# Four graph layers on one core: late chunks cross the layer's end, chunk windows narrow, DVE steps are grouped

## The chip, the cores and the metric

One core of a Trainium2 chip runs the whole kernel. The metric is device time in microseconds, from the execution's start to its end; lower is better.

## The reference

There are 6250 nodes with 256 features and 106,250 edges, sorted by destination (two directions of 50,000 random edges and one loop at each node). Four graph convolutions run one after the other, and two layer norms with a residual.

```python
def sage_conv(h, src, dst, Wl, bl, Wr):
    agg = segment_sum(h[src], dst)                  # sum over incoming edges
    mean = agg / maximum(deg, 1)[:, None]
    return mean @ Wl.T + bl + h @ Wr.T

h  = relu(layernorm(x) * gamma + beta)
x1 = layernorm(x + sage_conv(h, ...))               # layer 0
h  = relu(sage_conv(x1, ...))                       # layer 1
h  = relu(sage_conv(h, ...))                        # layer 2
out = layernorm(x1 + sage_conv(h, ...))             # layer 3
```

## The kernel before

**Tiles.** Nodes are handled in 49 tiles of 128. Features are kept as two float16 parts, in SBUF (`hp`) and, as rows of 1 KB, in HBM (`h_dram`, one per layer).

**Two ways to sum over edges.** For the first 30 tiles the edge counts are made into a dense matrix A, in 15 strips of 256 destination nodes each. A strip is built once, in layer 0, from one-hot columns (`count` on PE, `keep` on ACT, `hot` on DVE), written to HBM (3.1 MB a strip) and loaded again in each later layer. `aggregate` runs over the 49 source tiles of a strip, four matmuls of 256 columns each. For the other 19 tiles (10 units of two tiles, the last of one) POOL gathers the source rows of 128 edges at a time into `msg`, a ring of 20 slots; such a chunk is added by `add_chunk` on PE with four matmuls against a one-hot matrix of destinations (`hot_dst`, made by DVE for four chunks at a time), 64 columns wide from `CHUNK_BASE` on. There are 341 chunks a layer. A chunk's edges must lie in its window; the program counts them at the start, and where one lies outside, all engines take a general path that goes through the edges tile by tile.

**The order is a table of steps.** A step is one source tile of one strip: 49 a strip, 735 a layer, and all engines walk the same list. At a step PE does a projection if one is due (`project`: 12 matmuls, six with the neighbours' sums and six with the node's own features turned by DMA), then the chunks due, then the tile of the strip, then counts in layer 0. `GATHER_FROM` and `GATHER_PACE` say at which step of the layer each chunk stands: from step 30 on, every 2.05 steps, so the last at step 726 of 735. `plan_jobs` makes a `Job` of each tile's projection: a strip's two tiles 5 and 17 steps behind the strip, units at 29 and 41 steps, and at the layer's end `CLOSING`: the last strip's tiles at 4 and 10 and the last unit's tile 48 at 16 steps behind the end (5, 15 and 25 in the layers with a norm; in layer 0 all unit tiles are done earlier).

**After a projection.** Three steps behind it DVE begins `finish`: neighbours, own, then in layers 0 and 3 residual, statistics, variance, (ACT's root), deviation and normed, and, but for layer 3, two parts of the new features. They stand one a step in DVE's list, so steps that make hot columns can stand between. SP then stores the tile's row of `h_dram`, 7 steps behind a projection (14 with a norm).

**What waits for what.** The first gather of a layer needs all 49 stores of the layer before:

```python
pool.wait_ge(self.h_out, 16 * (NT // PT + NT * layer))
for c in range(CH):
    wait(pool, self.chunk_done, m - MSG + 1)     # a slot of the ring is free
```

The first strip of a layer takes the source tiles in the order in which they were finished, so it starts while the last tiles are still being projected. Sums of a unit are taken out of PSUM by ACT (`unit_sums`) and DVE (`unit_rest`), of a strip by `strip_sums` and `strip_rest`.

## Time and profile before

| | |
|---|---|
| median of 3 runs | 2106.98 us (2106.58 to 2111.24) |
| profiled execution | 2107.83 us, its span 2106.1 us |
| PE busy in the span | 1846.9 us, 88% |
| POOL busy | 1357.1 us, 64% |
| DVE busy | 923.0 us, 44% |
| mean granted TensorE clock | 0.945 of full speed |

The span is what lies between the first and the last instruction. Matmuls overlap in the busy times, since each is listed with its whole passage; the distance from start to start is what one costs. A gather on POOL is listed with the time that its issue takes, not with its landing. Line numbers are those of the kernel before.

### The profile page before, as it was taken

The numbers are of one execution on the slowest core, as the hardware profiler recorded it, in microseconds if no ns is written. First come the engines' busy times: TensorE is split into PE (matmuls) and PEld (weight loads), VectorE is DVE, ScalarE is ACT, GpSimd is POOL, SyncE is SP. The second block draws the span as 40 slices with busy tenths as digits, with TensorE's granted clock in tenths as the row PEclk, the third lists the DMA queues.
The fourth block names the chain that finished last, engine by engine and source line by source line (L and its number), as shares of the span: only waits on it lengthen the run. The fifth ranks groups of instructions, "written<-read, shape, count | busy, mean of one in ns | idle before, by whom it ended". The sixth has DMA issues, their size and how long they took to land.

```text
span 2106.1 us, 49582 instructions
## 1 busy us (share of the span) xinstructions
PE 1846.9 (88%) x20584; PEld 1639.5 (78%) x20584; DVE 923.0 (44%) x2430; ACT 363.8 (17%) x774; POOL 1357.1 (64%) x1406
## 2 busy tenths in 40 slices
PE   1012999999999989999999989999999899999997
PEld 1001999988898878898888878888898698988886
DVE  6886678777777512222222212222232233333334
ACT  3222545544454100000000000000000000000000
POOL 3403776767674077777777377777775577777773
PEclk8555999999999999999999999999999999999999
DMA  3523778797978368998888389999896498999983
GB/s 136 184 70 86 238 226 249 235 235 234 238 233 214 123 208 243 249 246 224 247 248 204 90 244 247 224 246 257 239 238 154 158 251 228 267 260 264 237 267 101
DMA packets 271756, 449.80 MB, mean 214 GB/s; under 512 B 162608, under 2 KB 219056, under 8 KB 264368
## 3 DMA queue, kind: packets, MB, share of 16 engines
q1 hardware_dynamic: 204784, 264.61, 40.0%
q0 software_dynamic: 66752, 182.02, 36.6%
q8 instruction: 168, 2.75, 0.6%
q14 instruction: 52, 0.43, 0.1%
HBM read 331.89 MB, written 88.83 MB: 200 GB/s over the span
## 4 chain that ended last, share of the span: by engine, by line
PE 69%; DMA 17%; POOL 2%; issue 1%; DVE 1%; ACT 1%; SPq 0%; DVEq 0%; ACTq 0%
PE f_ps_agg L1074 49%; DMA f_msg<-h_dram,chunk_src 14%; PE f_ps_proj L1035 10%; PE f_ps_gather L1053 7%; PE f_ps_build L1014 4%; DMA f_res<-in_x_dram 2%; POOL f_msg L1148 2%; ACT f_a L1105 0%; DMA f_deg_n<-f_deg_dram 0%; DMA f_deg_dram<-deg 0%; SPq L1345 0%; DMA h_dram<-hp 0%; DVE f_y L1227 0%; DVE f_y L1220 0%; DVE f_y L1214 0%
## 5 line engine op out<-in xcount | busy, mean ns | idle before, releaser
L1148 POOL DMA_INDIRECT f_msg<-h_dram,chunk_src x1364 | 1315.0, 964 | 661.9 <-issue 349.4
L1074 PE MATMUL f_ps_agg<-f_a,hp 128*128 128x256 f16 x11760 | 1533.3, 274 | 0.6 <-ACT f_a L1105 0.6
L1074 PEld LDWEIGHTS f_ps_agg<-f_a,hp 128*128 128x128 f16 x11760 | 1058.0, 98 | 105.3 <-ACT f_a L1105 1.0
L1053 PE MATMUL f_ps_gather<-f_hot_dst,f_msg 128*128 128x64 f16 x5456 | 386.2, 193 | 64.0 <-DMA f_msg<-h_dram,chunk_src 62.6
L1053 PEld LDWEIGHTS f_ps_gather<-f_hot_dst,f_msg 128*128 128x128 f16 x5456 | 340.1, 97 | 108.2 <-issue 79.3
L1214 DVE SCALAR_TENSOR_TENSOR f_y<-f_ps_proj,f_c_sum,vec 128x256 f32<-128x256 f32 x196 | 94.6, 482 | 623.1 <-PE f_ps_proj L1035 607.8
L1105 ACT ACTIVATE f_a<-f_ps_build 128x392 f16<-128x392 f32 x480 | 236.9, 497 | 274.7 <-PE f_ps_build L1014 254.8
L1014 PE MATMUL f_ps_build<-f_hot_key,f_hot_lo 128*128 128x196 f16 x960 | 197.5, 257 | 26.6 <-DVE f_hot_lo L1169 22.8
L1112 ACT ACTIVATE f_sums_t<-f_ps_agg 128x512 f16<-128x512 f32 x60 | 35.8, 597 | 844.6 <-PE f_ps_agg L1074 836.4
L1035 PE MATMUL f_ps_proj<-f_w,f_root_t 128*128 128x256 f16 x1176 | 163.4, 276 | 0.3 <-DMA f_root_t<-hp 0.2
L1169 DVE TENSOR_TENSOR f_hot_key<-iota,key_t 128x784 f16<-128x784 f16 x240 | 134.5, 560 | 58.7 <-PE f_ps_build L1014 55.6
L1188 DVE SCALAR_TENSOR_TENSOR f_sums_t<-f_ps_agg,f_sums_t 128x512 f16<-128x512 f32 x60 | 41.5, 691 | 270.4 <-ACT f_sums_t L1112 253.8
L1014 PEld LDWEIGHTS f_ps_build<-f_hot_key,f_hot_lo 128*128 128x128 f16 x960 | 92.2, 99 | 51.3 <-DVE f_hot_lo L1169 19.7
L1035 PEld LDWEIGHTS f_ps_proj<-f_w,f_root_t 128*128 128x128 f16 x1176 | 116.3, 99 | 15.9 <-DMA f_root_t<-hp 1.2
L1035 PE MATMUL f_ps_proj<-f_w,f_sums_t 128*128 128x256 f16 x720 | 101.3, 278 | 2.7 <-DVE f_sums_t L1188 1.5
L1169 DVE TENSOR_TENSOR f_hot_lo<-iota,lo_t 128x512 f16<-128x512 f16 x240 | 100.5, 419 | 0.0
L1181 DVE TENSOR_TENSOR f_hot_dst<-iota,chunk_dst 128x256 f16<-128x256 f16 x344 | 94.7, 281 | 8.1 <-PE f_ps_gather L1053 8.1
L1220 DVE SCALAR_TENSOR_TENSOR f_y<-f_ps_proj,c_root,f_y 128x256 f32<-128x256 f32 x196 | 94.7, 483 | 6.2
L1035 PEld LDWEIGHTS f_ps_proj<-f_w,f_sums_t 128*128 128x128 f16 x720 | 71.3, 100 | 12.4 <-issue 1.8
L1134 ACT ACTIVATE f_dev<-f_mv,eps 128x1 f32<-128x1 f32 x98 | 28.4, 290 | 295.0 <-DVE f_mv L1236 278.3
L440 PE MATMUL w_ps<-ident,w_chunk_src 128*128 128x128 f32 x3 | 0.9, 439 | 77.4 <-DVE w_chunk_dst L495 77.4
L1195 DVE SCALAR_TENSOR_TENSOR f_sums_g<-f_ps_gather,f_sums_g 128x512 f16<-128x512 f32 (+1 forms) x40 | 26.5, 663 | 87.3 <-ACT f_sums_g L1120 73.0
(113 smaller groups left out, 665.8 us busy)
## 6 DMA issues: line engine op xcount, KB each, us to landing
f_a<-f_a_dram SPq DMA_DIRECT2D x39, 3136.0 KB
f_a_dram<-f_a SPq DMA_DIRECT2D x15, 3136.0 KB
f_msg<-h_dram,chunk_src POOLq DMA_INDIRECT x1364
h_dram<-hp SPq DMA_DIRECT2D x147, 128.0 KB
f_root_t<-hp SPq DMA_TRANSPOSE x784
hp<-in_x_dram SPq DMA_DIRECT2D x7, 896.0 KB, 5.7
h_dram<-hp SPq DMA_DIRECT2D x7, 896.0 KB
f_res<-in_x_dram SPq DMA_DIRECT2D x49, 128.0 KB
```

Of the source, the lines that this page charges most:

```text
L1014: nc.tensor.matmul(self.ps_build[:, g // 2 % 2, (g % 2) * KW:(g % 2 + 1) * KW], self.hot_lo[:, batch % RING, g % HB // IN, :, g % IN], sel ...
L1035: done = nc.tensor.matmul(self.ps_proj[:, side, :], own[:, part, k, :], self.w[:, job.layer % 2, w_part, side, k, :], start=(i == 0 and k ...
L1053: done = nc.tensor.matmul(self.ps_gather[:, unit % 2, k, base:base + CW], self.msg[:, m % MSG, part * D + k * P:part * D + (k + 1) * P], s ...
L1074: done = nc.tensor.matmul(self.ps_agg[:, b, k, :], self.hp[:, layer % 2, tile, part, k * P:(k + 1) * P], self.a_sb[:, slot, tile, :], star ...
L1105: nc.scalar.activation(self.a_sb[:, s % 2, :, 2 * GD * j:2 * GD * (j + 1)], self.ps_build[:, j % 2, 0:2 * KW].rearrange("p (d h) -> p h d" ...
L1112: nc.scalar.activation(self.sums_t[:, 0], self.ps_agg[:, q % 2], ACT.Copy, scale=SCALE_SUMS).then_inc(self.sums_hi, 1)
L1148: pool.indirect_dma_start(out=self.msg[:, m % MSG, :], out_offset=None, in_=self.h_dram[layer], in_offset=bass.IndirectOffsetOnAxis(ap=sh. ...
L1169: nc.vector.tensor_tensor(hot_t[:, batch % RING], sh.iota[:, 0:width, :].unsqueeze(1).to_broadcast([P, HB // IN, width, IN]), keys.unsquee ...
L1181: nc.vector.tensor_tensor(self.hot_dst[:, batch % HD], sh.iota[:, 0:CW, :].unsqueeze(1).to_broadcast([P, HB // IN, CW, IN]), places.unsque ...
L1188: nc.vector.scalar_tensor_tensor(out=self.sums_t[:, 1], in0=self.ps_agg[:, q % 2], scalar=SCALE_SUMS, in1=self.sums_t[:, 0], op0=ALU.mult, ...
L1214: nc.vector.scalar_tensor_tensor(out=y, in0=self.ps_proj[:, 0, :], scalar=self.c_sum[:, layer, i:i + 1], in1=vec[:, layer, :], op0=ALU.mul ...
L1220: nc.vector.scalar_tensor_tensor(out=y, in0=self.ps_proj[:, 1, :], scalar=self.c_root[:, layer:layer + 1], in1=y, op0=ALU.mult, op1=ALU.ad ...
```

## The change

- **Chunks across the layer's end.** Chunks of layers 1 to 3 start at step 46 and stand 2.09 steps apart, so the last stands at step 756, 21 steps into the first strip of the next layer (or behind the end, in layer 3). In layer 0 the pace goes from 2.0 to 1.95 (last at 669, before 686). At the layer's end come the last strip's tiles at 5 and 13 steps behind it (4 and 11 in layer 0) and unit tiles 47 and 48 at 21 and 27. `UNIT_OUT` puts a unit's sums behind its last chunk and the projections of the unit ahead of it.
- **Narrower windows.** A chunk's window is as wide as the drift of a random destination count from its mean asks, 26 to 54 columns in most units and 56 at the end of the last, instead of 64, the same for the four chunks of a batch. Their sum over 341 chunks makes a mean of 41.9. The plan that comes with the inputs has a fourth row, the width, which the count of edges inside compares with.
- **Grouped DVE steps.** In layers 1 to 3, and for the last strip of layer 0, the steps of `finish` stand together: both y steps, then residual to variance, then deviation and normed, then both parts. SP's stores and ACT's roots stand earlier accordingly.

PE at the end of layer 1 and in the first strip of layer 2. Before, from the last chunk on (`f_ps_gather`; `f_ps_agg` x4 is one tile, `f_ps_proj` is a projection):

```order
L1053 MATMUL f_ps_gather<-f_hot_dst,f_msg 128x64 x4
L1074 MATMUL f_ps_agg<-f_a,hp 128x256 x4
L1035 MATMUL f_ps_proj<-f_w,f_sums_g 128x256 x6
L1035 MATMUL f_ps_proj<-f_w,f_root_t 128x256 x6
L1074 MATMUL f_ps_agg<-f_a,hp 128x256 x48
L1035 MATMUL f_ps_proj<-f_w,f_sums_t 128x256 x6
L1035 MATMUL f_ps_proj<-f_w,f_root_t 128x256 x6
L1074 MATMUL f_ps_agg<-f_a,hp 128x256 x24
L1035 MATMUL f_ps_proj<-f_w,f_sums_t 128x256 x6
L1035 MATMUL f_ps_proj<-f_w,f_root_t 128x256 x6
L1074 MATMUL f_ps_agg<-f_a,hp 128x256 x24
L1035 MATMUL f_ps_proj<-f_w,f_sums_g 128x256 x6
```

The same place now, the last two chunks of layer 1 and the first of layer 2:

```order
L1090 MATMUL f_ps_gather<-f_hot_dst,f_msg 128x56 x4
L1111 MATMUL f_ps_agg<-f_a,hp 128x256 x8
L1072 MATMUL f_ps_proj<-f_w,f_sums_g 128x256 x6
L1072 MATMUL f_ps_proj<-f_w,f_root_t 128x256 x6
L1090 MATMUL f_ps_gather<-f_hot_dst,f_msg 128x56 x4
L1111 MATMUL f_ps_agg<-f_a,hp 128x256 x24
L1072 MATMUL f_ps_proj<-f_w,f_sums_g 128x256 x6
L1072 MATMUL f_ps_proj<-f_w,f_root_t 128x256 x6
L1111 MATMUL f_ps_agg<-f_a,hp 128x256 x76
L1090 MATMUL f_ps_gather<-f_hot_dst,f_msg 128x26 x4
```

From the last chunk to the last projection there were 25 tiles and three projections; there are six tiles now, and 19 tiles from there to the next layer's first chunk.

PE at the end of layer 3, where no further strip follows. Before, from the last chunk to the last projection's start:

```order
L1053 MATMUL f_ps_gather<-f_hot_dst,f_msg 128x64 x4
L1074 MATMUL f_ps_agg<-f_a,hp 128x256 x4
L1035 MATMUL f_ps_proj<-f_w,f_sums_g 128x256 x6
L1035 MATMUL f_ps_proj<-f_w,f_root_t 128x256 x6
L1074 MATMUL f_ps_agg<-f_a,hp 128x256 x32
L1035 MATMUL f_ps_proj<-f_w,f_sums_t 128x256 x6
L1035 MATMUL f_ps_proj<-f_w,f_root_t 128x256 x6
L1035 MATMUL f_ps_proj<-f_w,f_sums_t 128x256 x6
L1035 MATMUL f_ps_proj<-f_w,f_root_t 128x256 x6
L1035 MATMUL f_ps_proj<-f_w,f_sums_g 128x256 x6
```

And now, from the strip's end on:

```order
L1090 MATMUL f_ps_gather<-f_hot_dst,f_msg 128x56 x4
L1072 MATMUL f_ps_proj<-f_w,f_sums_t 128x256 x6
L1072 MATMUL f_ps_proj<-f_w,f_root_t 128x256 x6
L1090 MATMUL f_ps_gather<-f_hot_dst,f_msg 128x56 x12
L1072 MATMUL f_ps_proj<-f_w,f_sums_t 128x256 x6
L1072 MATMUL f_ps_proj<-f_w,f_root_t 128x256 x6
L1090 MATMUL f_ps_gather<-f_hot_dst,f_msg 128x56 x16
L1072 MATMUL f_ps_proj<-f_w,f_sums_g 128x256 x6
L1072 MATMUL f_ps_proj<-f_w,f_root_t 128x256 x6
L1090 MATMUL f_ps_gather<-f_hot_dst,f_msg 128x56 x4
L1072 MATMUL f_ps_proj<-f_w,f_sums_g 128x256 x6
L1072 MATMUL f_ps_proj<-f_w,f_root_t 128x256 x6
```

Three projections stood behind the last tile of the strip; four stand there now, with the last chunks between them (two more of 32 columns stand just ahead).

DVE at the end of layer 1. Before, the steps of the last tile, tile 48 (both y steps, then the two parts of `hp`):

```order
L1214 SCALAR_TENSOR_TENSOR f_y<-f_ps_proj,f_c_sum,vec 128x256
L1220 SCALAR_TENSOR_TENSOR f_y<-f_ps_proj,c_root,f_y 128x256
L1253 TENSOR_SCALAR hp<-f_y 128x256
L1181 TENSOR_TENSOR f_hot_dst<-iota,chunk_dst 128x256
L1258 SCALAR_TENSOR_TENSOR hp<-f_y,hp 128x256
L1181 TENSOR_TENSOR f_hot_dst<-iota,chunk_dst 128x256 x3
```

Now, the last unit's rest (`f_sums_g`), then tiles 47 and 48:

```order
L1233 SCALAR_TENSOR_TENSOR f_sums_g<-f_ps_gather,f_sums_g 128x2x128
L1252 SCALAR_TENSOR_TENSOR f_y<-f_ps_proj,f_c_sum,vec 128x256
L1258 SCALAR_TENSOR_TENSOR f_y<-f_ps_proj,c_root,f_y 128x256
L1291 TENSOR_SCALAR hp<-f_y 128x256
L1296 SCALAR_TENSOR_TENSOR hp<-f_y,hp 128x256
L1252 SCALAR_TENSOR_TENSOR f_y<-f_ps_proj,f_c_sum,vec 128x256
L1258 SCALAR_TENSOR_TENSOR f_y<-f_ps_proj,c_root,f_y 128x256
L1291 TENSOR_SCALAR hp<-f_y 128x256
L1296 SCALAR_TENSOR_TENSOR hp<-f_y,hp 128x256
L1219 TENSOR_TENSOR f_hot_dst<-iota,chunk_dst 128x2x52
```

The unit's rest stands ahead of the steps of tile 47, whose projection is ahead of the last chunk on PE, and the hot columns of the next layer stand behind both tiles.

The core of the diff:

```diff
+def reach(c):
+    p = CHUNK_UNIT[c]
+    nodes = (c + 1 - UNIT_FIRST[p]) * P * NODES / EDGES
+    if p == NU - 1 and nodes > 80:
+        return 56
+    return min(2 * int(6 + 5.5 * (16 * nodes) ** 0.5 * NODES / EDGES), CW)
+BATCH_WIDTH = [max(reach(c) for c in range(b * HB, min(CH, (b + 1) * HB))) for b in range(-(-CH // HB))]
...
-CLOSING = (4, 10, 16)
-CLOSING_NORM = (5, 15, 25)
-GATHER_FROM = (6, 30, 30, 30)
-GATHER_PACE = (2.0, 2.05, 2.05, 2.05)
+CLOSING = ((4, 11), (5, 13), (5, 13), (5, 13))
+LATE_SLOTS = (21, 27, 33, 39, 45)
+GATHER_FROM = (6, 46, 46, 46)
+GATHER_PACE = (1.95, 2.09, 2.09, 2.09)
...
+    def together(self):
+        return self.layer > 0 or (self.strip is not None and self.strip % NS == NS - 1)
+    def sqrt_lag(self):
+        return Y_LAG + (2 if self.together else 5)
+    def z_lag(self):
+        return Y_LAG + (4 if self.together else 9)
+    def h_lag(self):
+        return Y_LAG + ((5 if self.together else 11) if self.norm else 2)
...
-        slots.append(end + closing[2])
+        slots += [end + lag for lag in LATE_SLOTS]
         for p, tiles in enumerate(UNIT_TILES):
-            ready = chunk_step(layer, UNIT_FIRST[p] + UNIT_CHUNKS[p] - 1) + 6
+            out = max(chunk_step(layer, UNIT_FIRST[p] + UNIT_CHUNKS[p] - 1), jobs[-1].project_at if p else 0) + 1
+            UNIT_OUT[out] = layer * NU + p
+            ready = out + 4
...
-                        self.ps_gather[:, unit % 2, k, base:base + CW],
+                        self.ps_gather[:, unit % 2, k, base:base + width],
...
-                        self.hot_dst[:, batch % HD, c % HB // IN, :, c % IN],
+                        self.hot_dst[:, batch % HD, c % HB // IN, 0:width, c % IN],
...
+            if job.together:
+                steps = [begin, spread, None, scaled] if norm else [begin]
+                return steps + ([pieces] if layer < LAYERS - 1 else [])
+            return [neighbours, own, residual, statistics, variance, None, None, deviation, normed,
+                    first_part, second_part]
```

## Rows read from the trace of the kernel before

**Rows 1.** The page's chain by engine, and its chunk weight loads: busy, mean ns.
```profile
PE 69%; DMA 17%; POOL 2%; issue 1%; DVE 1%; ACT 1%; SPq 0%; DVEq 0%; ACTq 0%
...
L1053 PEld LDWEIGHTS f_ps_gather<-f_hot_dst,f_msg 128*128 128x128 f16 x5456 | 340.1, 97 | 108.2 <-issue 79.3
```

**Rows 2.** Stages, layers 0 to 3: length; PE, PEld, DVE, ACT, POOL busy; clock; DMA.
```profile
209.00:729.00 520.00, 515.53 (x5850) 468.63 (x5851) 375.68 (x1036) 245.20 (x523) 320.63 (x321) 1.00 0.79 225
735.20:1164.00 428.80, 406.22 (x4597) 360.34 (x4596) 106.96 (x281) 13.73 (x23) 325.20 (x341) 0.98 0.84 232
1192.30:1620.50 428.20, 407.36 (x4636) 361.82 (x4634) 106.13 (x281) 13.73 (x23) 324.57 (x341) 0.99 0.86 232
1646.80:2075.50 428.70, 407.94 (x4597) 361.29 (x4595) 142.39 (x456) 25.79 (x67) 325.03 (x341) 0.98 0.90 244
```

**Rows 3.** Groups by line on POOL, 1192 to 1621 (layer 2): idle before, by releaser.
```profile
L1148 POOL DMA_INDIRECT f_msg<-h_dram,chunk_src x341 | 324.6, 952 | 131.9 <-issue 73.1 <-PE f_ps_gather L1053 30.5 <-DMA h_dram<-hp 28.3
```

**Rows 4.** The chain in order of time, within layer 1: start, us, what.
```profile
1010.38 0.87 PE f_ps_agg L1074 x8
1011.25 0.12 PE f_ps_gather L1053 x4
...
1021.17 1.31 PE f_ps_proj L1035 x12
...
1057.50 10.61 DMA f_msg<-h_dram,chunk_src
```

**Rows 5.** Timeline from layer 1's last gather to layer 2's first: start, us, what, idle before.
```profile
1163.07 0.95 POOL L1148 DMA_INDIRECT f_msg<-h_dram,chunk_src  x1 [0.30 <-issue]
...
1171.96 0.28 PE L1053 MATMUL f_ps_gather<-f_hot_dst,f_msg 128*128 128x64 f16 x4
...
1186.93 0.82 PE L1035 MATMUL f_ps_proj<-f_w,f_sums_g 128*128 128x256 f16 x6
...
1188.51 0.48 DVE L1214 SCALAR_TENSOR_TENSOR f_y<-f_ps_proj,f_c_sum,vec 128x256 f32<-128x256 f32 x1 [2.14 <-PE f_ps_proj L1035]
...
1189.96 0.42 DVE L1258 SCALAR_TENSOR_TENSOR hp<-f_y,hp 128x256 f16<-128x256 f32 x1
...
1192.35 0.94 POOL L1148 DMA_INDIRECT f_msg<-h_dram,chunk_src  x1 [28.33 <-DMA h_dram<-hp]
```

**Rows 6.** Timeline: layer 2's last gather and chunk, layer 3's first gather.
```profile
1619.53 0.95 POOL L1148 DMA_INDIRECT f_msg<-h_dram,chunk_src  x1 [0.30 <-PE f_ps_gather L1053]
...
1626.49 0.28 PE L1053 MATMUL f_ps_gather<-f_hot_dst,f_msg 128*128 128x64 f16 x4
...
1646.88 0.94 POOL L1148 DMA_INDIRECT f_msg<-h_dram,chunk_src  x1 [26.40 <-DMA h_dram<-hp]
```

**Rows 7.** Timeline: layer 0's last projection (tile 29) to layer 1's first chunk.
```profile
727.49 0.82 PE L1035 MATMUL f_ps_proj<-f_w,f_sums_t 128*128 128x256 f16 x6
...
729.07 0.48 DVE L1214 SCALAR_TENSOR_TENSOR f_y<-f_ps_proj,f_c_sum,vec 128x256 f32<-128x256 f32 x1 [1.58 <-PE f_ps_proj L1035]
...
735.21 0.94 POOL L1148 DMA_INDIRECT f_msg<-h_dram,chunk_src  x1 [68.61 <-DMA h_dram<-hp]
...
738.46 0.28 PE L1053 MATMUL f_ps_gather<-f_hot_dst,f_msg 128*128 128x64 f16 x4 [2.94 <-DMA f_msg<-h_dram,chunk_src]
```

**Rows 8.** Timeline: layer 3 from its last gather on.
```profile
2074.55 0.95 POOL L1148 DMA_INDIRECT f_msg<-h_dram,chunk_src  x1 [0.30 <-issue]
...
2084.77 0.28 PE L1053 MATMUL f_ps_gather<-f_hot_dst,f_msg 128*128 128x64 f16 x4
...
2090.33 0.60 ACT L1112 ACTIVATE f_sums_t<-f_ps_agg 128x512 f16<-128x512 f32 x1 [3.05 <-PE f_ps_agg L1074]
...
2093.41 0.48 DVE L1214 SCALAR_TENSOR_TENSOR f_y<-f_ps_proj,f_c_sum,vec 128x256 f32<-128x256 f32 x1 [1.24 <-PE f_ps_proj L1035]
...
2098.74 1.02 PE L1035 MATMUL f_ps_proj<-f_w,f_root_t 128*128 128x256 f16 x6 [0.16 <-DMA f_root_t<-hp]
...
2099.97 0.48 DVE L1214 SCALAR_TENSOR_TENSOR f_y<-f_ps_proj,f_c_sum,vec 128x256 f32<-128x256 f32 x1
```

More of the change, by code:

```diff
@@ L45 @@
 W_BATCH = 4
-HB = 4
 IN = 2
@@ L870, in plan_jobs @@
         end = (layer + 1) * LAYER_STEPS
-        closing = CLOSING_NORM if layer in NORM_LAYERS else CLOSING
         slots = []
@@ L918 @@
         BATCHES_AT.setdefault(max(chunk_step(layer, b * HB) - HOT_LEAD, 0), []).append((layer, b))
-assert all(chunk_step(layer, CH - 1) < (layer + 1) * LAYER_STEPS for layer in range(LAYERS))
 def groups_at(h):
@@ L1128, in scalar @@
                 strip_sums(q - 1)
-            if step - 1 in UNIT_ENDS:
-                unit_sums(UNIT_ENDS[step - 1])
-            job = job_at(step - SQRT_LAG)
-            if job and job.norm:
+            if step in UNIT_OUT:
+                unit_sums(UNIT_OUT[step])
+            job = ROOT_STEP.get(step)
+            if job:
                 act.wait_ge(self.var_done, job.m + 1)
@@ L1357, in sync @@
                              ).then_inc(self.res_in[job.m % RES], 16)
-            job = job_at(step - Y_LAG - 9)
-            if job and job.norm:
+            job = Z_STEP.get(step)
+            if job:
                 sp.wait_ge(self.z_done, job.m + 1)
@@ L1362, in sync @@
                              ).then_inc(self.z_out[job.m % RES], 16)
-            for lag, norm in ((Y_LAG + 11, True), (Y_LAG + 4, False)):
-                job = job_at(step - lag)
-                if job and job.norm == norm and job.layer < LAYERS - 1:
-                    sp.wait_ge(self.piece_done, job.n + 1)
-                    sp.dma_start(rows(self.h_dram[job.layer + 1], job.tile),
-                                 self.hp[:, (job.layer + 1) % 2, job.tile].rearrange("p c d -> p (c d)")
-                                 ).then_inc(self.h_out, 16)
+            job = H_STEP.get(step)
+            if job:
+                sp.wait_ge(self.piece_done, job.n + 1)
+                sp.dma_start(rows(self.h_dram[job.layer + 1], job.tile),
+                             self.hp[:, (job.layer + 1) % 2, job.tile].rearrange("p c d -> p (c d)")
+                             ).then_inc(self.h_out, 16)
         for b in range(RES):
```

71 lines of the change are left out of this document (46 added, 25 removed).

## The prediction

> **What bounds the kernel now.** The page comes first, and it misleads: the chain that ended last is 69% PE [rows 1], so one would look for less PE work. The busy times by stage correct that. In the stage of layer 0 PE is busy 515.53 of 520 us; in the gather stages of layers 1, 2 and 3 it is busy 406 to 408 of some 428, while POOL does 341 gathers in each, in 428.8, 428.2 and 428.7 us [rows 2]. So ask what POOL waits for there: in layer 2 it is busy 324.6 us, and its idle time is 73.1 and 30.5 us, which is 0.30 between one gather and the next whatever ends it, and one piece of 28.3 us that a store of h ends [rows 3]. POOL goes at a fixed 1.257 us a gather and stops once a layer. From the first gather's start to the last one's it is 735.21 to 1163.07, 1192.35 to 1619.53, 1646.88 to 2074.55, so 427.9, 427.2 and 427.7 us [rows 5 to 8]. The span is then one line along POOL: 735.2 + 427.9 + 29.3 + 427.2 + 27.3 + 427.7 + 31.5 = 2106.1. The pieces that a change can move are the 735.2 of the start and layer 0, the two turns of 29.3 and 27.3, and the tail of 31.5 behind the last gather.
>
> PE against that: one tile of an aggregation (four matmuls) takes 0.437 (eight take 0.87), a chunk 0.12, a projection 1.31 [rows 4]. A layer is 735 x 0.437 + 341 x 0.12 + 49 x 1.31 = 321 + 41 + 64 = 426 us, against a period of 457 (735.21 to 1192.35). PE has 31 us to spare in each of the later layers and waits them out on gathers, whose landing takes up to 10.6 us while a strip of A is loaded [rows 4]. In layer 0, with the counts on top, PE is the bound.
>
> **What a turn is made of.** In layer 1 the last gather starts at 1163.07 and PE adds it at 1171.96: a lag of 8.9 (7.0 in layer 2, 10.2 in layer 3) [rows 5, 6, 8]. Then 20.4 us pass until 1192.35: nine tiles to the strip's end, sixteen tiles of the next strip and four projections in between, as the plan puts tile 48 at 16 behind the end; its projection starts at 1186.93, DVE takes it up at 1188.51 (1.58 later), is done at 1190.38 (1.87), and the store lands and POOL wakes 1.97 later [rows 5].
>
> **The two turns.** After the change the last chunk stands 21 tiles behind the layer's end, and only six tiles and tile 48's projection follow it. From the add: 0.12 + 6 x 0.437 = 2.74 to the projection, + 1.58 + 1.87 + 1.97 = 8.2 us in place of 20.4. DVE must put the unit's rest and tile 47's two y steps ahead of that projection: 0.1 + ACT 0.4 + 0.4 + 1.0, some 2.1 us, which the six tiles hide; were they short, the excess would be added. SP's store waits for the pieces alone: the next transposes are issued two steps behind it. The lag grows a little: from 9 ahead of the end to 21 behind it PE has 30 tiles, 14 chunks and four projections, 13.1 + 1.7 + 5.2 = 20.0 us, while POOL does 14.4 gathers in 18.1; against that one projection fewer stands ahead of this stretch (1.3). I take + 0.6, so 9.5 and 7.6. The turns become 17.7 and 15.8, where 29.3 and 27.3 stand: **- 23.1**. Between, nothing is lost: after the store PE is near tile 37 of the new strip, reaches the first chunk (tile 46) 4 us after the first gather starts, and an undisturbed gather takes 3.25 (735.21 to 738.46 [rows 7]). The ring of 20 slots covers 25 us, so POOL does not stop there either; in layer 1 PE comes 9 us after the first gather, still within the ring.
>
> **The tail.** The strip's end now comes while eleven gathers are still out: 13.8 us before the last one's start, plus the lag of 10.2, plus two tiles and a chunk (1.0), is 2.6 before the last start. From the strip's end (ACT's sums at 2090.33) it is 3.1 us to the first DVE step at 2093.41, and then one job each 3.28 ((2099.97 - 2093.41) / 2); the last one, with its store, takes 6.13 to the end of the span [rows 8]. There were three jobs behind the strip; there are four now, with the last unit's rest (0.4) in between: - 2.6 + 3.1 + 3 x 3.28 + 0.4 + 6.1 = 16.8. One thing is dearer: six matmuls at 2098.74 take 1.02 where 0.82 is the rule [rows 5, 8], so PE, mostly idle there, is about to lose its clock; one projection at half of it adds 1.3. So 18.1 to 18.3 in place of 31.5: **- 13.2**. The grouping of DVE's steps adds nothing to a chain in which each step waits for the one before; it takes away the hot-column steps that could stand in between.
>
> **Layer 0.** Tile 29 is projected at 11, not 15: four tiles, 1.75, and a hot-column step no longer cuts into its chain (0.2). DVE is free just in time (its chain for tile 28 ends with the new projection's result), so **- 1.9** of 735.2 [rows 7]. The narrower chunks are the unknown. A pass of 256 columns costs 109 ns and one of 64 29 ns, so 0.417 ns a column and 2.5 fixed [rows 4]. The new widths are 26 to 56, mean 41.9. If the columns go on paying, that is 9.2 ns x 4 x 341 = 12.6 us in layer 0; if nothing below 64 columns is faster, 0. No row here is narrower than 64. I take **- 5**, below the middle: the saving must also get past DVE, busy 376 of 520 us there, in a fixed order [rows 2]. The Trainium skill (TensorE: Matmul & The Clock Gate, "Wait — 56ns, not 53.3ns?") gives the same slope and fixed part, and the 64-column row agrees with it, but says that matmuls never start less than about 25 ns apart however few the columns. By that rule the saving would be 4.2 ns x 1364, an estimate of 5.7 us, and most of the narrowing would be without effect. In layers 1 to 3 the narrowing gives PE 0 to 12.6 us more to spare and the time nothing, since POOL sets it: priced at nothing, and covered by POOL's 427 us. The new plan row and a compare with a tile in place of a number are one DVE step of 384 columns, under 0.5 us. The other paces (1.95, 2.09) move chunks but add none.
>
> **Sum.** - 23.1 - 13.2 - 1.9 - 5 = - 43.2 on a span of 2106.1. The profiled execution took 2107.83, so 2064.6; the median of the runs, 2106.98, lies 0.85 below that execution, which makes it 2063.8, rounded to **2064 us**, 2.0% faster. About 0.3% (6 us) is what a measurement here tells from no change.
>
> **The rivals.**
> First, **the lag eats part of it**: a last load of A keeps PE the full 11.6 us (a landing of 10.6 and the issue) behind POOL up to the last chunk, and the narrow chunks give nothing. For it: between two loads PE gains only a microsecond or two on POOL. Against: the lags of 7.0 to 10.2 at the same place. The turns are then 19.8 each (- 17.0), the tail 19.6 (- 11.9), layer 0 gives 1.9: - 31, so 2076; with the store also held up by a few us, 2080.
> Second, **all columns pay**: 12.6 in layer 0, and in the later layers PE follows POOL more closely, 1.5 us less lag at the two turns and the tail: - 43.2 - 7.6 - 4.5 = - 55, so 2052.
> Third, slower: **the weight loads come into the open**. Each takes 97 ns by itself [rows 1] and hides behind matmuls today. If a pass of 26 to 56 columns can no longer cover the load for the next, PE pays up to 97 in place of 29 ns: 68 x 1364 = 93 us a layer. Layer 0 pays all of it, the later ones what is over PE's slack (period after the change 445, work 426, so 19 us): 93 + 3 x 74 = 315, so about 2380. It decides from 19 us / 1364 = 14 ns a matmul on, and the time is above the old one from about 20 ns. Against it: at 64 columns the four pairs already run at 29 ns each, well under 97.
> Fourth, **POOL gets slower**: a gather's issue takes 0.999 us in layer 0, where DVE is busy 72% of the time, and 0.953 in the later layers at 25 to 33% [rows 2]. If DVE's grouped steps brought that figure to the later layers, 46 ns x 1023 = 47 us would give all of it back: 2111, no change. Against it: DVE's work there is the same or less. The Trainium skill (SBUF — State Buffer, "SBUF: two separate sides") has the mechanism: POOL cannot write descriptors while certain DVE steps hold the port they share. The two figures in layer 0 and later agree in direction; which steps hold it, no row here shows.
> Fifth, that it doesn't do what it says: an edge outside its narrower window sends all engines to the general path, which goes through 831 edge tiles a layer one by one, many times the present time. Counted on the reference's edges, the nearest is 7 columns inside its window.
>
> **How the numbers follow.** Forecast 0.70 (its own range 2057 to 2071), the lag 0.15, the columns 0.09, POOL 0.03, weight loads or the general path 0.03. The range 2050 to 2080 takes in the forecast, the lag with the late store and most of the columns' case. Faster by over 0.3% is the first three, 0.94; within it POOL's, 0.03; slower 0.03.
>
> **What would show it.** POOL's idle time ended by a store of h: 16 to 18 us at the turns out of layers 1 and 2, in place of 28.3 and 26.4; 427 us of gathers in each layer unchanged; the first gather of layer 1 near 728; 18 us from the last gather to the end. The spacing of four chunk matmuls shows what the columns do. The prediction is wrong if gathers come at more than 1.27 us, if POOL stops within a layer, or if another step than the last unit's projection releases it.

## The result, and the profile after

The changed kernel takes 2072.27 us (median of 5 runs, 2070.49 to 2082.4); its ratio to the kernel before is 0.984, with a 95% interval of 0.9814 to 0.9867. So it is 1.6% faster where 2.0% was forecast, and 8 us above the 2064 forecast: inside the range, but 1 us above the forecast's own range of 2057 to 2071, and 4 below the 2076 of the first rival. The profiled execution (span 2080.7 us) is the longest of the five. The same kernel was therefore profiled once more in the first experiment; that execution has a span of 2067.6. Both are read here; 11.8 of the 13.1 us between them lie in the gathers of layer 3 and the tail. First POOL's line in layer 2 of the first execution (answers to [rows 3]: busy and mean ns | idle time before, by what ended it):

```profile
L1185 POOL DMA_INDIRECT f_msg<-h_dram,chunk_src x341 | 325.4, 954 | 121.4 <-issue 71.9 <-PE f_ps_gather L1090 31.7 <-DMA h_dram<-hp 17.8
```

A gather takes what it took (954 ns, 952 before). The one piece ended by a store of h fell from 28.3 to 17.8 us. The stages of layers 1 to 3 from first to last gather (as [rows 2]) show PE with 404.8 to 412.7 us of work in 428 to 432:

```profile
729.60:1157.80 428.20, 412.26 (x4753) 366.64 (x4751) 107.30 (x288) 14.28 (x24) 324.58 (x341) 0.99 0.85 233
1175.60:1604.60 429.00, 412.66 (x4722) 365.84 (x4721) 108.63 (x291) 14.28 (x24) 325.37 (x341) 0.98 0.84 232
1621.10:2053.20 432.10, 404.84 (x4578) 357.56 (x4577) 142.54 (x456) 26.41 (x67) 323.75 (x341) 0.96 0.89 242
```

The span is again one line along POOL. Each piece is the distance between starts of gathers, the tail from the last of them to the end:

| piece, us | before | forecast | after, span 2080.7 | after, span 2067.6 |
|---|---|---|---|---|
| first gather of layer 1 | 735.2 | 728.3 | 729.6 | 729.8 |
| gathers of layers 1, 2, 3 | 427.9, 427.2, 427.7 | same | 427.3, 428.0, 431.2 | 427.4, 427.6, 427.7 |
| turn out of layer 1 | 29.3 | 17.7 | 18.7 | 17.5 |
| turn out of layer 2 | 27.3 | 15.8 | 17.5 | 17.5 |
| tail | 31.5 | 18.3 | 28.4 | 20.1 |

The timeline of the turn out of layer 1 in the first execution (start, us, engine; as [rows 5]):

```profile
1156.91 0.94 POOL L1185 DMA_INDIRECT f_msg<-h_dram,chunk_src  x1 [0.30 <-issue]
...
1167.56 0.27 PE L1090 MATMUL f_ps_gather<-f_hot_dst,f_msg 128*128 128x56 f16 x4
...
1170.28 0.82 PE L1072 MATMUL f_ps_proj<-f_w,f_sums_g 128*128 128x256 f16 x6
...
1171.86 0.48 DVE L1252 SCALAR_TENSOR_TENSOR f_y<-f_ps_proj,f_c_sum,vec 128x256 f32<-128x256 f32 x1 [1.46 <-PE f_ps_proj L1072]
...
1173.23 0.42 DVE L1296 SCALAR_TENSOR_TENSOR hp<-f_y,hp 128x256 f16<-128x256 f32 x1
...
1175.62 0.95 POOL L1185 DMA_INDIRECT f_msg<-h_dram,chunk_src  x1 [17.77 <-DMA h_dram<-hp]
```

From the add of the last chunk to POOL's restart it is 8.06 us, where 20.4 stood before. The lag ahead of it, from the last gather's start to its add, is 10.65 us (9.5 at both turns of the second execution, with 8.07 and 8.08 behind it).

Layer 3 and the tail are where the two executions part. In the first (as [rows 8]):

```profile
1990.87 1.46 PE L1072 MATMUL f_ps_proj<-f_w,f_root_t 128*128 128x256 f16 x6 [5.76 <-DMA f_root_t<-hp]
...
1993.61 0.94 POOL L1185 DMA_INDIRECT f_msg<-h_dram,chunk_src  x1 [4.06 <-PE f_ps_gather L1090]
...
2052.29 0.95 POOL L1185 DMA_INDIRECT f_msg<-h_dram,chunk_src  x1 [0.30 <-issue]
...
2060.42 0.60 ACT L1149 ACTIVATE f_sums_t<-f_ps_agg 128x512 f16<-128x512 f32 x1 [1.25 <-PE f_ps_agg L1111]
```

PE stood 5.76 us for a tile's transposed features, POOL's ring filled and it waited 4.06 us for a slot, and the strip's end came 8.1 us behind the last gather's start.

### The profile page after: what moved, and what is told of

It is laid out like the page before. It is cut to its first block, busy times and chain, and to the rows that moved or that the text cites. A ratio compares the mean times of both kernels' runs of the same rounds, so it can differ in the third digit from the quotient of the medians.

```text
span 2080.7 us, 49582 instructions
## 1 busy us (share of the span) xinstructions
PE 1821.6 (88%) x20584; PEld 1614.6 (78%) x20584; DVE 916.7 (44%) x2430; ACT 364.8 (18%) x774; POOL 1361.3 (65%) x1406
## 4 chain that ended last, share of the span: by engine, by line
PE 66%; DMA 16%; SPq 5%; issue 1%; POOL 1%; DVE 1%; ACT 1%; DVEq 0%
PE f_ps_agg L1111 48%; PE f_ps_proj L1072 9%; DMA f_msg<-h_dram,chunk_src 9%; PE f_ps_gather L1090 5%; DMA f_root_t<-hp 4%; SPq L1399 4%; PE f_ps_build L1051 4%; DMA f_res<-in_x_dram 1%; POOL f_msg L1185 1%; DMA f_res<-f_x_dram 1%; ACT f_a L1142 1%; DMA f_deg_dram<-deg 0%; DMA f_deg_n<-f_deg_dram 0%; SPq L1410 0%; SPq L1420 0%
## 5 line engine op out<-in xcount | busy, mean ns | idle before, releaser
L1111 PE MATMUL f_ps_agg<-f_a,hp 128*128 128x256 f16 x11760 | 1514.1, 273 | 0.6 <-ACT f_a L1142 0.6
L1111 PEld LDWEIGHTS f_ps_agg<-f_a,hp 128*128 128x128 f16 x11760 | 1046.0, 97 | 109.8 <-ACT f_a L1142 1.0
L1090 PEld LDWEIGHTS f_ps_gather<-f_hot_dst,f_msg 128*128 128x128 f16 x5456 | 330.5, 97 | 76.9 <-issue 48.5
L1090 PE MATMUL f_ps_gather<-f_hot_dst,f_msg 128*128 128x26 f16 (+8 forms) x5456 | 353.8, 182 | 40.3 <-DMA f_msg<-h_dram,chunk_src 40.1
L1072 PEld LDWEIGHTS f_ps_proj<-f_w,f_root_t 128*128 128x128 f16 x1176 | 116.5, 100 | 36.0 <-DMA f_root_t<-hp 20.6
L1051 PEld LDWEIGHTS f_ps_build<-f_hot_key,f_hot_lo 128*128 128x128 f16 x960 | 92.0, 99 | 53.6 <-DVE f_hot_lo L1206 20.3
L1219 DVE TENSOR_TENSOR f_hot_dst<-iota,chunk_dst 128x104 f16<-128x104 f16 (+9 forms) x344 | 77.1, 237 | 20.0 <-PE f_ps_gather L1090 19.9
L1157 ACT ACTIVATE f_sums_g<-f_ps_gather 128x512 f16<-128x512 f32 (+1 forms) x40 | 23.0, 574 | 297.2 <-PE f_ps_gather L1090 297.0
## 6 DMA issues: line engine op xcount, KB each, us to landing
f_a_dram<-f_a SPq DMA_DIRECT2D x15, 3136.0 KB, 12.4
```

The source lines that it names most:

```text
L1051: nc.tensor.matmul(self.ps_build[:, g // 2 % 2, (g % 2) * KW:(g % 2 + 1) * KW], self.hot_lo[:, batch % RING, g % HB // IN, :, g % IN], sel ...
L1072: done = nc.tensor.matmul(self.ps_proj[:, side, :], own[:, part, k, :], self.w[:, job.layer % 2, w_part, side, k, :], start=(i == 0 and k ...
L1090: done = nc.tensor.matmul(self.ps_gather[:, unit % 2, k, base:base + width], self.msg[:, m % MSG, part * D + k * P:part * D + (k + 1) * P] ...
L1111: done = nc.tensor.matmul(self.ps_agg[:, b, k, :], self.hp[:, layer % 2, tile, part, k * P:(k + 1) * P], self.a_sb[:, slot, tile, :], star ...
L1219: nc.vector.tensor_tensor(self.hot_dst[:, batch % HD, :, 0:width, :], sh.iota[:, 0:width, :].unsqueeze(1).to_broadcast([P, HB // IN, width ...
```

## The experiments

"Late store" means that SP's store of a layer-3 result stands 12 steps behind the projection, as before, and not 7. The runs without the crossing, with tile 48 later and with the last chunk or the last 48 chunks moved have the late store too; their diffs show only what else they change. Layer 3's waits are read from 1615 to 2045 us unless said otherwise.

### The same kernel again

> The changed kernel as it is, for a second profile. In the first one layer 3's gathers took 431.2 us (427.3 and 428.0 in layers 1 and 2), PE stood still for 5.8 us at 1991 us on the transposed features of one tile, and 28.4 us lay behind the last gather where 18.3 were forecast; its span of 2080.7 is the longest of five (2068.7 to 2080.7). Theory, the stall is an accident of one execution (a transfer that ran beside a load of A): span 2069 to 2073, layer 3's gathers 427.5, and 17 to 20 us behind the last of them. Rival, SP's order of issues makes the transposes late every time: the stall and a tail of 26 to 29 us come again, and it is something before the tail that varies.

2071.92 us (2069.29 to 2076.04), 0.9824 (0.9807 to 0.9841). The end of its layer 3:

```profile
2047.00 0.60 ACT L1149 ACTIVATE f_sums_t<-f_ps_agg 128x512 f16<-128x512 f32 x1 [1.25 <-PE f_ps_agg L1111]
...
2047.52 0.94 POOL L1185 DMA_INDIRECT f_msg<-h_dram,chunk_src  x1 [0.30 <-PE f_ps_gather L1090]
```

The strip's end is 0.5 us ahead of the last gather, and 20.1 us follow. The 5.76 us stall did not come back, but five shorter ones of the same kind did (8.5 us in all, rows further down; in the first execution five, 15.5 us in all). So the first execution was a bad case of something that is there in both.

### Chunk windows 64 wide again

```diff
-BATCH_WIDTH = [max(reach(c) for c in ...) ...]
+BATCH_WIDTH = [CW for b in range(-(-CH // HB))]
```

> All chunk windows 64 columns wide again, as in the kernel before; the rest of the changed kernel stays. Theory, the narrow windows give only what lies between 29 and 25 ns a matmul: layer 1's first gather comes 4 to 6 us later, layers 1 to 3 keep POOL's 427 to 428 us of gathers each and the turns, and the time is 4 to 6 us above that of the changed kernel. First rival, the columns go on paying: 12 us and more later, and the turns 1 to 2 us longer. Second rival, layer 0 is not bound by PE alone (DVE's order holds it): 0 to 2 us.

2078.65 us (2076.68 to 2082.01), 0.9851 (0.9834 to 0.9868): 6.7 us above the run beside it. The first gather of layer 1 comes at 734.97, 5.2 later; the turns are 19.7 and 19.1. Four chunk matmuls, from their start to the next tile's, with narrow windows (54 and 26 columns):

```profile
2036.28 0.27 PE L1090 MATMUL f_ps_gather<-f_hot_dst,f_msg 128*128 128x54 f16 x4
2036.38 1.03 PE L1111 MATMUL f_ps_agg<-f_a,hp 128*128 128x256 f16 x8
...
2039.65 0.25 PE L1090 MATMUL f_ps_gather<-f_hot_dst,f_msg 128*128 128x26 f16 x4
2039.75 1.03 PE L1111 MATMUL f_ps_agg<-f_a,hp 128*128 128x256 f16 x8
```

and with 64 columns:

```profile
2045.00 0.28 PE L1090 MATMUL f_ps_gather<-f_hot_dst,f_msg 128*128 128x64 f16 x4
2045.12 1.04 PE L1111 MATMUL f_ps_agg<-f_a,hp 128*128 128x256 f16 x8
```

0.10 us at 54 and at 26 columns alike, 0.12 at 64: about 25 ns a matmul at either narrow width, 30 at 64. That is the floor which the Trainium skill (TensorE: Matmul & The Clock Gate, "Wait — 56ns, not 53.3ns?") states, and the trace agrees. The theory holds for layer 0, not for the rest. The turns grew by 2.2 and 1.5 us, as its first rival had it, and all of that is the lag (11.6 and 11.0; 8.08 follow). PE's time per chunk is only part of it: from its highest value behind the last load of A to the last add, the lag falls by 0.8 and 0.7 us here and by 1.5 and 1.7 with narrow windows. The remainder is that highest value, 12.4 and 11.7 us in place of 11.0 and 11.2; it reached 12.7 with narrow windows too (in the run with tile 48 later), so it is not shown to come from the width. The gathers of layers 1 to 3 also took 1.0 to 1.7 us more each (956 to 958 ns a gather), for which no run shows a cause, and the tail was 16.3 us.

### The store of layer 3 late again

```diff
-        return Y_LAG + (4 if self.together else 9)
+        return Y_LAG + (4 if self.together and self.layer < LAYERS - 1 else 9)
```

> SP's store of the result of a layer-3 tile goes back to 12 steps behind the projection (7 in the changed kernel); DVE's steps stay grouped. SP waits at that store until the tile is normed, with the next transposes and residual loads queued behind it. Theory, this wait makes them late in layer 3: PE's long wait for transposed features near 1991 us goes, the strip's end in layer 3 comes earlier against the last gather, and the time is 3 to 8 us below that of the changed kernel run beside it. Rival, SP is not late but a transfer is slow now and then: the same time within 3 us.

2067.97 us (2066.46 to 2068.76), 0.9797 (0.978 to 0.9813). All its runs lie below all runs of the changed kernel beside it, by 4 us in the medians. What layer 3 waits for (us in total, times, longest), first in the changed kernel's second execution:

```profile
PE f_ps_proj L1072 <- DMA f_root_t<-hp: 8.5, 5, 2.5
...
DVE f_y L1265 <- DMA f_res<-f_x_dram: 40.7, 12, 5.2
```

and with the late store:

```profile
PE f_ps_gather L1090 <- DMA f_msg<-h_dram,chunk_src: 19.6, 20, 4.9
PE f_ps_proj L1072 <- DMA f_root_t<-hp: 0.4, 1, 0.4
...
DVE f_y L1265 <- DMA f_res<-f_x_dram: 18.5, 10, 3.0
```

But for 0.4 us PE waits for gathers only, as it should where POOL sets the time; the strip's end (2046.34) is 4.8 us ahead of the last gather (2051.12), and the tail is 15.5. What the early store does is seen on SP in the changed kernel's second execution, around the end of one strip:

```profile
1944.61 0.42 DVE L1265 TENSOR_TENSOR f_y<-f_y,f_res 128x256 f32<-128x256 f32 x1 [3.91 <-DMA f_res<-f_x_dram]
...
1946.72 0.34 SPq L1415 DMA_DIRECT2D out_dram<-f_res  x1
...
1953.66 6.09 SPq L1399 DMA_TRANSPOSE f_root_t<-hp  x4
...
1958.01 0.60 ACT L1149 ACTIVATE f_sums_t<-f_ps_agg 128x512 f16<-128x512 f32 x1 [1.25 <-PE f_ps_agg L1111]
...
1959.80 0.58 SPq L1415 DMA_DIRECT2D out_dram<-f_res  x1
1960.42 0.43 SPq L1370 DMA_DIRECT2D f_a<-f_a_dram  x1
1960.96 0.42 SPq L1410 DMA_DIRECT2D f_res<-f_x_dram  x1
1961.48 5.86 SPq L1399 DMA_TRANSPOSE f_root_t<-hp  x4
...
1977.79 0.83 PE L1072 MATMUL f_ps_proj<-f_w,f_root_t 128*128 128x256 f16 x6 [2.48 <-DMA f_root_t<-hp]
```

The load of A (L1370) goes out 2.41 us behind the strip's end. SP does not wait at the store just ahead of it: until 1959.75 it is still issuing transposes. It had stood from 1941.27 to 1946.72 at the store of an earlier tile, whose residual DVE got 3.91 us late, and two tiles' transposes were queued behind that store. The residual and the transposes behind the load move when it is nearly through: the load's packets run from 1961.89 to 1972.35, the residual's start at 1970.55, the transposes' take from 1971.96 to 1976.50, and PE, which needs them, goes on 19.8 us after the strip's end. Before the change layer 3's loads were issued within 0.24 us of the strip's end. In this execution six of twelve (from 1640 us on) are 0.55 to 2.41 us late, with the late store two by more than 1. The Trainium skill (DMA: Bandwidth & Descriptors, "Queues, rings and completion order") says that each DMA engine takes a ring's descriptors in order; the trace agrees, with 16.3 us from the first of these transposes' issue to their use.

### The crossing undone

```diff
-CLOSING = ((4, 11), (5, 13), (5, 13), (5, 13))
-LATE_SLOTS = (21, 27, 33, 39, 45)
-GATHER_FROM = (6, 46, 46, 46)
-GATHER_PACE = (1.95, 2.09, 2.09, 2.09)
+CLOSING = ((4, 11), (4, 10), (4, 10), (5, 15))
+LATE_SLOTS = ((), (16,), (16,), (25,))
+GATHER_FROM = (6, 30, 30, 30)
+GATHER_PACE = (1.95, 2.05, 2.05, 2.05)
```

> The late store of the run before, and the crossing undone in layers 1 to 3: chunks from step 30 on, 2.05 steps apart, the last 9 steps ahead of the end, and the closing tiles at 4, 10 and 16 steps (5, 15 and 25 in layer 3). Layer 0, narrow windows and grouping stay. Theory, the crossing is nearly all of the gain: the turns go back from 17.6 and 18.1 to 27 to 29 us, the tail behind the last gather from 15.5 to 30 to 32, so 33 to 38 us more than with the late store alone, 2101 to 2106. Rival, PE's lag behind POOL grew by as much as the crossing saves, or narrow windows and grouping carry a good part: 2085 to 2098.

2099.07 us (2094.6 to 2104.64), 0.9964 (0.9949 to 0.9979). Turns 28.8 and 28.3, tail 29.2. Against the late store's 0.9797 that is 0.0167, so the crossing is worth 35 us by the ratios, inside the theory's 33 to 38, and 31 by the medians, which come from different comparisons (2099.07 itself lies between the theory's 2101 and the rival's 2098). The profiles agree with the ratios: 11.2 and 10.1 us at the turns and 13.7 at the tail make 35.0. The rest of the change is 0.36%, 7.6 us.

### Tile 48 six steps later

```diff
-LATE_SLOTS = (21, 27, 33, 39, 45)
+LATE_SLOTS = ((21, 27), (21, 33), (21, 33), (21, 27))
```

> The late store, and the projection of the last unit's tile 48 moved from 27 to 33 steps behind the end of layers 1 and 2 (not of 3). Nothing else stands differently on PE. Theory, this projection releases POOL, and each tile ahead of it costs 0.437 us: both turns grow by 2.6 us, from 17.6 and 18.1 to 20.2 and 20.7, and the time by 5.2. Rival, PE is ahead of what releases POOL (a store, a landing, another tile): the turns stay within 1 us.

2070.67 us (2069.7 to 2074.16), 0.9831 (0.9807 to 0.9854). The turns grew to 22.3 and 20.8. Without the lag (11.3 and 9.7) that is 11.0 and 11.2 from the last add to the restart, where 8.1 stood: 2.9 and 3.1 us for six tiles, 2.6 forecast. So this projection does release POOL.

### DVE's steps one at a time

```diff
     def together(self):
-        return self.layer > 0 or (self.strip is not None and self.strip % NS == NS - 1)
+        if self.layer == 0:
+            return self.strip is not None and self.strip % NS == NS - 1
+        return self.project_at > LAYERS * LAYER_STEPS
...
-        return Y_LAG + ((5 if self.together else 11) if self.norm else 2)
+        return Y_LAG + ((5 if self.together else 11) if self.norm else 4)
...
```

> The grouping of DVE's steps undone in layers 1, 2 and 3 (one step of a tile's chain to each step of the table, as before), but for the four tiles behind the end of layer 3, which need it at their new distances; SP's store of a layer-3 result goes back with it, to 12 steps behind the projection. Crossing and narrow windows stay. Theory, grouping has no worth of its own and did harm only by the earlier store: the time is that of the changed kernel with the late store, 0.980 of the kernel before (2066 to 2070 us), PE's waits for transposed features in layer 3 are at most 1 us in all (8.5 in the changed kernel) and DVE's for residuals some 18 us (40.7). Rival, the grouped steps shorten a chain that counts: 3 us and more above that, with longer turns than 17.5 to 18.1 us.

2069.79 us (2068.97 to 2072.84), 0.982 (0.9798 to 0.9842). Layer 3 is as the theory said: a tail of 16.1 us and 0.5 us of waits for transposed features, though DVE still waits 31.3 us for residuals. The median lies in the theory's range, too. But the turns became 21.2 and 22.4 us, as the rival had it, with 11.6 and 10.5 from the last add to the restart in place of 8.07 (the profiled execution is the slowest of the four). SP's queue in the turn out of layer 1:

```profile
1162.80 7.90 SPq L1424 DMA_DIRECT2D h_dram<-hp  x3
1170.80 4.92 SPq L1403 DMA_TRANSPOSE f_root_t<-hp  x4
1175.76 1.68 SPq L1424 DMA_DIRECT2D h_dram<-hp  x1
...
1179.10 0.94 POOL L1187 DMA_INDIRECT f_msg<-h_dram,chunk_src  x1 [20.21 <-DMA h_dram<-hp]
```

DVE had the last tile ready at 1173.61, but its store, now two steps later in SP's list, stands behind four transposes of the next layer and goes out at 1175.76. So the theory was wrong that grouping has no worth: two steps later the store comes behind 4.92 us of transposes, which costs 3.5 and 2.4 us at the two turns. In layer 3 the shift of the result's store, five steps forward, costs.

### The early store issued by ACT

```diff
+            job = Z_STEP.get(step)
+            if job and job.layer == LAYERS - 1:
+                act.wait_ge(self.z_done, job.m + 1)
+                nc.scalar.dma_start(self.out[job.tile * P:(job.tile + 1) * P, :], self.res[:, job.m % RES, :]
+                                    ).then_inc(self.z_out[job.m % RES], 16)
...
-            if job:
+            if job and job.layer < LAYERS - 1:
                 sp.wait_ge(self.z_done, job.m + 1)
```

> The early store of a layer-3 result stays at 7 steps behind the projection, but ACT issues it and waits for the normed tile, so SP has no such wait in layer 3; all else as in the changed kernel. Theory, it is SP's waiting at the store, with transposes and residual loads behind it, that makes them late: waits for transposed features in layer 3 fall from 8.5 to under 1 us, those for residuals from 40.7 to 20 or less, and the time is 0.980 of the kernel before (2066 to 2070). Rival, the store's transfer itself, sent earlier beside a load of A, slows them: waits and time as in the changed kernel (0.983, 2072).

2067.09 us (2063.3 to 2071.25), 0.9802 (0.9779 to 0.9826). The median is the theory's, the waits are nearer the rival's: in layer 3 PE waits 9.8 us in six pieces for transposed features, DVE 28.6 for residuals, and the tail is 20.6, though every load of A is issued at the strip's end. But the profiled execution, 2071.25 us, is the slowest of the four and has the rival's time as well; what the three faster ones waited for is not shown. A late load is thus not needed for late transposes. That they are issued right behind one does not explain them either, since with the late store they are too (at 1960.73, behind the load at 1959.34), and PE waits 0.4 us. Undecided between the two.

### Transposes earlier

```diff
-ROOT_LEAD, Y_LAG, RES_LEAD = 20, 3, 16
+ROOT_LEAD, Y_LAG, RES_LEAD = 28, 3, 16
```

> Transposes of a tile's own features are queued on SP 28 steps ahead of its projection in place of 20; their three buffers stay. Theory, transposes that land late hold PE in layer 3: they come some 3 us earlier where a buffer is free, and the time is 2 to 6 us below that of the changed kernel. Rival, the buffers are the limit, so that SP waits at a transpose for a free one and what stands behind it (residual loads, stores of h) gets later: no change, or 2 to 10 us slower, with the two turns between the layers longer than 17.8 and 16.6 us of POOL's idle time.

2097.22 us (2096.25 to 2103.87), 0.9948 (0.9927 to 0.9968): 25 us slower. The turns hardly changed (18.8 and 17.5); 23 of the 27 us by which this execution is longer than the changed kernel's second are in layer 3. Its gathers take 439.8 us, the tail 31.2, loads of A go out up to 5.73 us behind the strip's end, and DVE waits:

```profile
DVE f_y L1265 <- DMA f_res<-f_x_dram: 83.5, 16, 9.9
```

The direction is the rival's, and residuals are late as it had it, but its price of 2 to 10 us was far too low and its sign, longer turns, is missing: the harm is in layer 3, the only one that loads both strips of A and residuals.

### Some transposes ahead of the load

```diff
+ROOT_ISSUE = {job.project_at - (30 if job.layer == LAYERS - 1 and job.project_at % STRIP_STEPS == 29
+                                and job.project_at < LAYERS * LAYER_STEPS else ROOT_LEAD): job for job in JOBS}
...
-            job = job_at(step + ROOT_LEAD)
+            job = ROOT_ISSUE.get(step)
```

> The changed kernel with the early store as it is, but in layer 3 the transposes for the tile projected 29 steps into a strip are issued 30 steps ahead of it in place of 20, and so ahead of the load of A that SP issues at a strip's start, not behind it. Theory, PE waits for these transposes because they share the queue with a load of A and land when it does, 18 to 20 us behind the strip's end, and the early store only pushes both later: PE's waits for transposed features in layer 3 fall from 8.5 us to under 1, the strip's end comes 3 us and more ahead of the last gather (0.5 in the changed kernel), and the time is that of the late store, 0.980 (2066 to 2069). Rival, the early store harms by something else (the load itself, which it delays by 2 us in half of the strips): the waits move from transposes to gathers, and the time stays at 0.983, 2071 to 2073.

2104.18 us (2101.6 to 2110.8), 0.999 (0.9979 to 1.0001): the gain is gone. PE waits for no transposes any more, as the theory said. But loads of A go out 5.7 to 9.4 us late in nine of twelve strips, and the residuals behind them are what is late now:

```profile
DVE f_y L1268 <- DMA f_res<-f_x_dram: 91.3, 13, 12.3
...
PE f_ps_gather L1093 <- DVE f_hot_dst L1222: 17.2, 5, 6.2
PE f_ps_proj L1075 <- DVE f_sums_g L1236: 13.2, 2, 7.1
```

DVE goes in order, so hot columns and unit sums queue behind a residual, PE waits for them, POOL's ring fills, and layer 3's gathers take 451.3 us. Neither expectation had this.

### Residuals ahead of the load

```diff
+RES_STEP = {job.project_at - (30 if job.layer == LAYERS - 1 and job.project_at < LAYERS * LAYER_STEPS else RES_LEAD): job
+            for job in JOBS if job.norm}
...
-            job = job_at(step + RES_LEAD)
+            job = RES_STEP.get(step)
```

> The changed kernel with the early store as it is, but in layer 3 the loads of residuals are issued 30 steps ahead of a projection in place of 16 (not for the four tiles behind the end). Two reasons for the harm of the early store are left. If it is the residuals (they stand behind the store in SP's order and land late, DVE waits for them with unit sums and hot columns behind it): DVE's waits for residuals in layer 3 fall from 40.7 to 15 us or less and the time is 0.980 of the kernel before (2066 to 2069). If it is the transposed features: PE's waits for them stay at 8 us or more and the time at 0.983 or above (2071 to 2076).

2063.58 us (2062.08 to 2066.65), 0.9804 (0.9788 to 0.982). No wait for residuals is left in layer 3; PE's for transposed features are 7.5 us in five pieces, the longest of 5.7 early in the layer, and made up by its end: the last lag is 5.0 and the tail 16.3 us. Loads of A are even later than in the changed kernel (0.5 to 4.5 us behind the strip's end in nine of twelve), so a late load by itself does not cost the time. That speaks for the residuals, by the time that each case gave. Its interval overlaps that of the changed kernel, though, and 64-wide windows with the early store also had a tail of 16.3.

### The last chunk seven steps earlier

```diff
-CLOSING = ((4, 11), (5, 13), (5, 13), (5, 13))
-LATE_SLOTS = (21, 27, 33, 39, 45)
-GATHER_PACE = (1.95, 2.09, 2.09, 2.09)
+CLOSING = ((4, 11), (4, 9), (4, 9), (5, 13))
+LATE_SLOTS = ((21, 27), (14, 20), (14, 20), (21, 27))
+GATHER_PACE = (1.95, 2.07, 2.07, 2.09)
```

> The late store, and in layers 1 and 2 the chunks stand 2.07 steps apart, so that the last comes 14 steps behind the layer's end in place of 21; tiles 47 and 48 are projected at 14 and 20 in place of 21 and 27, the last strip's tiles at 4 and 9. Layer 3 keeps its plan. Theory, a turn is PE's lag behind POOL at the last chunk (9.5 and 10.1 us with the late store alone) and 8.1 us from that chunk's add to POOL's restart; seven tiles fewer ahead of the last chunk take 3.06 us from the lag and nothing from the rest, so both turns are 14.5 to 15.1 us long and the time is 6 us below the late store alone: 0.977 of the kernel before, 2060 to 2064 us. Rival, the lag is that of the gather's landing, not of PE's place in the table (PE waits for the last gathers), so the turns stay within 1 us and so does the time.

2065.77 us (2063.34 to 2067.27), 0.9801 (0.9788 to 0.9815), as with the late store alone. Turns 18.1 and 18.1, both lags 10.1, with 8.07 and 8.08 behind them. Layer 1's last load of A goes out at 1097.47, 59 us ahead of the last gather (some 47 gathers); PE's last waits for gathers come behind it, at chunks 293 and 294, and whatever the table saved before them is waited out. So it is the rival's result, though PE does not wait for the last landings: the reading left is that the last load sets the lag, which the next run tests.

### The last 48 chunks closer together

```diff
 def chunk_step(layer, c):
-    return layer * LAYER_STEPS + GATHER_FROM[layer] + int(c * GATHER_PACE[layer])
+    bend = max(c - 292, 0) * 0.225 if layer in (1, 2) else 0
+    return layer * LAYER_STEPS + GATHER_FROM[layer] + int(c * GATHER_PACE[layer] - bend)
...
-GATHER_PACE = (1.95, 2.07, 2.07, 2.09)
+GATHER_PACE = (1.95, 2.10, 2.10, 2.09)
```

> As the run with the last chunk at 14 steps behind the end, but in layers 1 and 2 the first 292 chunks stand 2.10 steps apart and the last 48 only 1.875, with the same last step. Theory, PE's lag behind POOL is set anew by the last load of A of a layer (chunks near 291 to 294 are the last for which PE waits) and from there PE gains only what its place in the table gives it: 48 chunks with 0.195 steps fewer each, at 0.437 us, take 4.1 us from the lag of 10.1. Turns of 14 to 15 us in place of 18.1, time 6 to 8 us below the earlier run (2065.8), 0.976 to 0.977 of the kernel before. Rival, the lag stays at 9 to 10 us whatever the table says there (projections of the closing tiles or landings set it): turns of 17.5 to 18.5, time unchanged.

2056.7 us (2054.6 to 2061.18), 0.9774 (0.9759 to 0.9789): below the changed kernel and the kernel before, and below the run before this one, by 9 us in the medians and 6 by the ratios. Turns 13.6 and 13.9: lags of 5.5 and 5.8 us, with 8.07 behind each. Behind the last load the lag is at most 11.2 and 10.9 us, in the run before 11.4 and 11.6; from there to the last add it falls by 5.7 and 5.0, there by 1.3 and 1.5. So the closer chunks take 4.3 and 3.5 us, where 4.1 was forecast: the theory's mechanism is borne out. POOL's line in layer 2:

```profile
L1186 POOL DMA_INDIRECT f_msg<-h_dram,chunk_src x341 | 325.1, 953 | 116.2 <-issue 71.9 <-PE f_ps_gather L1091 31.7 <-DMA h_dram<-hp 12.5
```

## Why the prediction came out as it did

**POOL sets the time: right.** Gathers take 426 to 429 us a layer but where SP's queue is late in layer 3 (431.2 in the first execution, 439.8 and 451.3 in the runs that move transposes), and the span is the sum of the pieces along POOL. None of the rivals in which matmuls or gathers get dearer came about: a chunk takes 0.10 us, a gather 949 to 958 ns, with grouped DVE steps and without.

**The turns: 8.2 us from the last add was right** (8.06 to 8.09 wherever tile 48 stands six steps behind the last chunk and DVE's steps are grouped), and so was the step that SP's store must stand ahead of the next transposes; the run with single steps gives it a price of 2.4 to 3.5 us. **The lag was mis-sized.** "The lag grows a little ... so 9.5 and 7.6" measured 10.65 and 9.4 in the first execution, 9.5 and 9.5 in the second. The working took the lag of before in each layer, 8.9 and 7.0, and counted PE's steps against POOL's from 9 ahead of the end on. The last load of A sets the lag (at most 11.0 and 11.2 us behind it in the second execution), and from there PE gains too little to undo it, 1.5 and 1.7 us, as the first rival said. The 9.5 forecast for layer 1 was met in one execution out of two; the 7.6 for layer 2 was the miss. This cost 1.6 us over both turns in the second execution, 2.7 in the first.

**The tail's "2.6 ahead of the last start" failed.** It took layer 3's lag of before, 10.2, for the chunk eleven gathers ahead of the last, and let the grouping change nothing but DVE's order. The grouping also moved SP's store of the result by five steps, in front of loads and transposes. That lag was 20.8 us in the first execution and 12.1 in the second, so the strip's end came 8.1 us behind the last gather and 0.5 ahead of it; with the late store the lag is 7.9 and the strip's end 4.8 ahead. Tails of 28.4 and 20.1 us in place of 18.3 are the largest miss, 2 to 10 us. That the early store costs time is shown, 4 us by the late store's run. Which of the late transfers weighs most, residuals or transposes, is not settled. With single steps DVE waited 31.3 us for residuals and PE 0.5 for transposed features, with early residuals none and 7.5, and the tails were 16.1 and 16.3; in the execution with ACT's store it was 28.6 and 9.8, and the tail 20.6.

**The chain behind the strip's end came out by luck.** It took 20.3 and 20.6 us to the end of the span, where 3.1 + 3 x 3.28 + 0.4 + 6.1 + 1.3 = 20.7 was forecast. But the 1.3 for a projection at half the clock did not occur: the last projection's two halves took 0.83 us each, the others 0.81 to 0.83, and the granted clock from 2055 to 2061 us was 1.00 (2.4 GHz); it was 0.54 from there on, when PE had 0.25 us of work left. In its place PE waited for that projection's transposed features, 1.74 us (1.44 in the first execution), a wait for which the sum has no term. With the late store the lower level (0.50, 1.2 GHz, from 2059 us on) did catch PE's last six matmuls: 1.40 us, where 0.82 is the rule. The second execution's last projection:

```profile
2057.85 0.83 PE L1072 MATMUL f_ps_proj<-f_w,f_sums_g 128*128 128x256 f16 x6 [1.85 <-DVE f_y L1258]
2060.43 0.83 PE L1072 MATMUL f_ps_proj<-f_w,f_root_t 128*128 128x256 f16 x6 [1.74 <-DMA f_root_t<-hp]
```

**Layer 0: -5 for narrow windows was about right** (5.2 in one pair of executions; among executions with the same layer 0 the first gather varies from 727.0 to 730.4). It was a choice between 0 and 12.6. The second rival, that all columns pay, is out: 26 columns cost what 54 do. The strip's last tile gave 1.8 of the 1.9 (13.57 us from the strip's end to the first gather, 15.38 before). Together the first gather came 5.4 to 5.6 us earlier in the two executions, not 6.9; with the spread just named, that difference is no clear miss.

**The sum in the second execution:** 1.5 too little from layer 0, 1.6 at the turns, 1.8 at the tail, less 0.2 in the gathers: the 4.7 by which its span of 2067.6 is above 2106.1 - 43.2 = 2062.9. The median of 2072.27 lies 3 us above that execution's 2069.29. Where the runs that were not profiled lost this is not shown; in the longest it was layer 3 and the tail.
